# A four-layer graph network on one core: the second normalisation's place in ScalarE's order, a readout scaled while it leaves PSUM, and an earlier store of complete rows

## The chip, the core and the metric

The kernel runs on one core of a Trainium2 chip. A core has five engines that run their own instruction streams and meet only at semaphores: TensorE (PE in the profile; its weight loads are PEld), VectorE (DVE), ScalarE (ACT), GpSimd (POOL) and SyncE (SP, which here only issues transfers). The metric is the time of one execution on the device, in microseconds.

## The reference, cut to what is computed

100,000 nodes with 64 features and 50,000 edges, sorted by their target. Four layers, each on the normalised, rectified features and each added to them. The change touches the first two.

```python
def gcn_conv(x, src, dst, W, b, n_nodes):
    deg = segment_sum(ones, dst)
    dinv = where(deg > 0, rsqrt(maximum(deg, 1.0)), 0.0)
    norm = dinv[src] * dinv[dst]
    h = x @ W
    return segment_sum(h[src] * norm[:, None], dst) + b

h = maximum(layernorm(x), 0);  x = x + gcn_conv(relu(gcn_conv(h, W1, b1)), W2, b2)
h = maximum(layernorm(x), 0);  x = x + relu(layernorm(segment_sum(attention * msg, dst) + bias))
h = maximum(layernorm(x), 0);  x = x + rgcn(batch_norm(rgcn(h)))
h = maximum(layernorm(x), 0);  x = x + attention_layer(h)
```

## The kernel before

Edges lie in 49 chunks of 8 steps on 128 partitions, so that one tile of a chunk is 128 x 8 x 64 numbers. The program is a row of stages with a barrier between two of them: the structure of the edges, the nodes, `convolution(True)` (tiles `ca_...`), `convolution(False)` (tiles `cb_...`), the scores and softmax of the second layer, `weighted()` (tiles `w_...`, shown so in the profile, which leaves digits out), and the relational and attention layers. Behind a stage that sums along the edges a short `carry` adds what crosses partitions.

Within a stage every engine runs its own loop over the chunks, and the order of its instructions is the order in which they are written out. `leading` interleaves a first step for chunk k+1 with a second for chunk k, and `skewed` gives VectorE its round: `front(c+1)`, `middle(c)`, `back(c+1)`, `finish(c-1)`. Tiles that have two buffers alternate with the chunk; `ready` waits until a chunk's data is there, `free` waits until the buffer's last user, two chunks ago, is done.

In the second convolution a round goes like this. GpSimd gathers eight columns of `cb_g` (L811). VectorE's `front` copies the chunk's columns of `slots` to `cb_cur` (L1429) and makes `cb_x` and `cb_h` (L1432 to L1437). TensorE turns `cb_h` (L1381), multiplies the chunk before it into `cb_m_ps` (L1391), and passes 1,024 columns of node rows through `cb_o_ps` (L1400, L352). ScalarE's `product` copies `cb_ht`, `cb_m` (L1343) and the node rows `cb_ny` (L1358) out of PSUM, and then does `next_norm` for the chunk two before: the squares `cb_usq` of the centred result `cb_u` (L1043) and, when VectorE has summed them to `cb_uvar` (L1047), the root `cb_usd` (L1051). VectorE's `finish` then makes `cb_h_next` from it (L1449), sums `cb_m` along the steps into `cb_s` (L1508), scales that by 1/sqrt(degree) of the target (L1490), adds the bias (L1492) and the node's own row `cb_target` (L1494) to get the readout `cb_y`, and centres it to `cb_u`. SP issues, for each chunk, the loads of `cb_nx` and `cb_target` and the stores of `cb_y`, `cb_ny` (to `x_kept`) and `cb_h_next`.

In the first convolution ScalarE's turn is: `ca_sq`, `ca_sd`, `ca_usq` of the newer chunk, then `ca_ht`, `ca_m`, eight pieces of `ca_kept` (L1351) and `ca_usd` of the older one. VectorE's `front` makes the switch `ca_off` (L1423) ahead of the copy `ca_x` (L1425), and before it waits until `ca_kept`, the user of that buffer, is done.

In `weighted()` VectorE's `front` multiplies `w_m` by the attention and sums it (`w_s`), and its `middle` finishes the rows of the chunk before, `w_full` (L2067). SP runs `streamed`: in the step of chunk n it loads `w_m` of n, stores `w_s` of n-1 and loads `w_base` of n-1 (`early`), and stores `w_full` of n-4 (`late`).

Of the kernel before, what the change touches and what calls it, by code (L numbers as in the profile page):

```python
# [20 lines left out]
ALU = mybir.AluOpType  # L21
# [4 lines left out]
D = 64  # L26
# [199 lines left out]
def build(nc, A, out):  # L226
# [33 lines left out]
    with top:  # L260
# [779 lines left out]
        def squares(act, x, sq, centred, squared, c):  # L1040

            ready(act, centred, c)
            nc.scalar.activation(sq, x, ACT.Square).then_inc(squared[c.k], 1)  # L1043
# [166 lines left out]
        def convolution(first):  # L1210
# [3 lines left out]
            with ctx:  # L1214
# [106 lines left out]
                def _(act):  # L1321
                    def norm(c):
                        if first:
                            squares(act, x[c.k][:, :, :], sq[c.k][:, :, :], centred, squared, c)
                            deviation(act, var[c.k][:, :], sd[c.k][:, :], summed, rooted, c)
                            squares(act, u[c.k][:, :, :], usq[c.k][:, :, :], ucentred, usquared, c)

# [3 lines left out]
                    def next_norm(c):  # L1331
                        squares(act, u[c.k][:, :, :], usq[c.k][:, :, :], ucentred, usquared, c)
                        next_root(c)

                    def product(c):
# [3 lines left out]
                        nc.scalar.activation(ht[c.k][:, :], t_ps[c.k][:, :], ACT.Copy).then_inc(ht_ready[c.k], 1)  # L1339

                        ready(act, m_made, c)
                        free(act, s_ready, c)
                        nc.scalar.activation(m[c.k][:, :, :], m_ps[c.k][:, :].rearrange("p (t d) -> p t d", d=D),  # L1343
                                             ACT.Copy).then_inc(m_ready[c.k], 1)
                        if first:
# [7 lines left out]
                            last.then_inc(kept_ready[c.k], 1)  # L1353
                            next_root(c)
                        else:
                            ready(act, n_made, c)
                            free(act, ny_out, c, 16)
                            nc.scalar.activation(ny[c.k][:, :, :], o_ps[c.k][:, :].rearrange("p (t d) -> p t d", d=D),  # L1358
                                                 ACT.Copy).then_inc(ny_ready[c.k], 1)
                            if not (isinstance(c.half, int) and c.half == 0):  # L1360
                                next_norm(at(c.half - 1, c.k))
                    leading(act, CH, norm, product)
# [44 lines left out]
                def _(dve):  # L1407
# [5 lines left out]
                    def front(c):  # L1413
                        ready(dve, gathered, c, 16 * T)
                        if first:
# [5 lines left out]
                                                    g[c.k][:, :, D + 1]))  # L1421
                            free(dve, kept_ready, c)
                            dve.tensor_scalar(off[c.k][:, :], g[c.k][:, :, D + 1], 0.0, None,  # L1423
                                              ALU.is_equal).then_inc(off_ready[c.k], 1)
                            st.link(dve.tensor_copy(x[c.k][:, :, :], g[c.k][:, :, 0:D]))  # L1425
                            dve.sem_inc(used[c.k], 1)
                            centre(dve, st, x[c.k][:, :, :], mean[c.k][:, :], T, centred, c)
                        else:
                            st.link(dve.tensor_copy(cur[c.k][:, :, :],  # L1429
                                                    slots[:, bass.ds(c.index, 1), :, :].rearrange("p o s t -> p (o s) t")))  # L1430
# [45 lines left out]
                    def finish(c):  # L1476
# [11 lines left out]
                        if not first:  # L1488

                            st.link(dve.tensor_tensor(y[c.k][:, :, :], s[c.k][:, :, :], bc(fcur[:, DINV_DST, :], T),  # L1490
                                                      ALU.mult))
                            st.link(dve.tensor_tensor(y[c.k][:, :, :], y[c.k][:, :, :], rb(B2_L0, T), ALU.add))  # L1492
                            ready(dve, xd_in, c, 16)
                            st.link(dve.tensor_tensor(y[c.k][:, :, :], y[c.k][:, :, :], target[c.k][:, :, :], ALU.add))  # L1494
# [21 lines left out]
        def carry(tag, raw, table=None, more=None, stats=False, base=None):  # L1516
# [3 lines left out]
            with ctx:  # L1520
# [53 lines left out]
                def _(dve):  # L1574
# [6 lines left out]
                    dve.wait_ge(got, 32 if base is not None else 16)  # L1581
                    if more == "scaled":

                        st.link(dve.scalar_tensor_tensor(lead[:, :], carried[:, :], slots[:, 0, DINV_DST, 0:1],
                                                         lead[:, :], ALU.mult, ALU.add))
                    else:
                        st.link(dve.tensor_tensor(lead[:, :], lead[:, :], carried[:, :], ALU.add))
                    if more is not None:
# [391 lines left out]
        def weighted():  # L1980
            ctx = ExitStack()
            with ctx:
# [22 lines left out]
                def _(sp):  # L2005
# [4 lines left out]
                    def early(c):  # L2010
                        ready(sp, s_ready, c)
                        sp.dma_start(edge_cols(rows(raw1), c), s[c.k][:, :, :]).then_inc(s_out[c.k], 16)
                        free(sp, y_ready, c)
                        sp.dma_start(base[c.k][:, :, :], edge_cols(rows(x1d), c)).then_inc(base_in[c.k], 16)

                    def late(c):
                        ready(sp, y_ready, c)
                        sp.dma_start(edge_cols(rows(x2), c), full[c.k][:, :, :]).then_inc(y_out[c.k], 16)
                    streamed(sp, CH, loads, early, late)
                    for k in range(2):  # L2020
# [926 lines left out]
```

## Time and profile before

| | us |
|---|---|
| runs: median of three | 6634.92 |
| runs: lowest and highest | 6623.7 and 6676.22 |
| the profiled execution, its own time | 6672.99 |
| span of the profiled execution | 6671.3 |
| busy in the span: VectorE | 4719.6 (71%) |
| TensorE | 3701.0 (55%) |
| GpSimd | 3187.8 (48%) |
| ScalarE | 1974.2 (30%) |

The profile is of one execution. A busy share is a mean over stages with different limits, so the stage that an edit touches is read by itself: first its length and each engine's busy time, then which wait ends last in a round. In the rows below, a time behind `|` in a group of instructions is what the engine stood idle ahead of it, and the name behind `<-` is what ended that. In a timeline the first two numbers are the start and the duration in microseconds, and a bracket holds the idle time ahead.

### The profile page before, as it was taken

The page shows a single profiled execution, that of the slowest core. Times are in us where ns is not written, and L with a number is a line of the kernel's source. Part 1 is how long each engine was busy: PE and PEld are TensorE (multiplying, and loading weights), DVE is VectorE, ACT ScalarE, POOL GpSimd, SP SyncE. Part 2 cuts the span into 40 slices and gives each one's busy share as a digit, 9 for nine tenths or more (in the row PEclk, how much of TensorE's full clock was granted, in tenths as well). Part 3 has the DMA queues.
Part 4 walks back from the last instruction along what each step waited for, and adds up shares of the span by engine and source line. Part 5 has one row for each costly group of instructions (what it writes and reads, how often), then busy time and mean ns, then how long its engine had stood idle before and what let it go on. Part 6 is the DMA issues. An engine that isn't in the chain of part 4 may idle for free. (4 is left out here: it accounts for less than half of the span.)

```text
span 6671.3 us, 83190 instructions
## 1 busy us (share of the span) xinstructions
PE 3701.0 (55%) x20524; PEld 2961.9 (44%) x20547; DVE 4719.6 (71%) x10001; ACT 1974.2 (30%) x4181; POOL 3187.8 (48%) x3171
## 2 busy tenths in 40 slices
PE   6425545543333345999800038888688985444443
PEld 3212222221111115999800037777488985444442
DVE  9868867774444445777777758888567776888886
ACT  0013323331111112444322223333233332444443
POOL 7424456655333324555200034444255554777776
PEclk8656655555555556888755559999777777666665
DMA  1136633324333333434223346666499995343342
GB/s 54 31 104 188 187 103 94 89 91 98 101 101 105 102 99 74 94 87 91 54 74 99 98 92 123 125 125 126 94 222 253 248 248 140 108 108 108 109 108 72
DMA packets 518233, 771.74 MB, mean 116 GB/s; under 512 B 191131, under 2 KB 210053, under 8 KB 518150
## 3 DMA queue, kind: packets, MB, share of 16 engines
q1 hardware_dynamic: 412430, 670.05, 29.6%
q0 software_dynamic: 101024, 99.79, 15.8%
q10 hardware_dynamic: 4696, 1.07, 0.1%
q14 instruction: 65, 0.53, 0.0%
q8 instruction: 18, 0.29, 0.0%
HBM read 426.51 MB, written 348.28 MB: 116 GB/s over the span
## 5 line engine op out<-in xcount | busy, mean ns | idle before, releaser
L811 POOL DMA_INDIRECT cb_g<-sum0a,last_i x392 | 389.8, 994 | 549.4 <-DVEq L1433 440.3
L811 POOL DMA_INDIRECT ra_g<-x,last_i x392 | 374.8, 956 | 422.2 <-DVEq L2367 312.4
L811 POOL DMA_INDIRECT rb_g<-sum2a,last_i x392 | 408.1, 1041 | 310.9 <-DVEq L2367 179.3
L811 POOL DMA_INDIRECT a_g<-h,last_i x392 | 385.9, 984 | 317.5 <-DVEq L1834 207.4
L1875 PE MATMUL rb_m_ps<-wrel,rb_by_rel 128*128 128x64 f32 x3136 | 486.3, 333 | 68.5 <-DVEq L2384 68.5
L1875 PEld LDWEIGHTS rb_m_ps<-wrel,rb_by_rel 128*128 128x128 f32 x3136 | 480.8, 248 | 75.5 <-DVEq L2384 75.5
L811 POOL DMA_INDIRECT ca_g<-x_info,src_i x392 | 389.4, 993 | 203.2 <-issue 115.0
L822 POOL DMA_INDIRECT out<-a_y,out_i x392 | 401.6, 1025 | 138.5 <-issue 118.6
L811 POOL DMA_INDIRECT a_g<-sum2b,last_i x392 | 395.3, 1008 | 119.5 <-issue 119.5
L1875 PE MATMUL a_m_ps<-wrel,a_by_rel 128*128 128x64 f32 x3136 | 418.6, 302 | 0.0
L1875 PEld LDWEIGHTS a_m_ps<-wrel,a_by_rel 128*128 128x128 f32 x3136 | 413.0, 218 | 0.0
L1381 PE MATMUL cb_t_ps<-ident,cb_h 128*128 128x128 f32 x196 | 54.6, 434 | 617.6 <-DVE cb_h L1437 617.6
L1875 PE MATMUL ra_m_ps<-wrel,ra_by_rel 128*128 128x64 f32 x3136 | 368.6, 280 | 0.0
L1875 PEld LDWEIGHTS ra_m_ps<-wrel,ra_by_rel 128*128 128x128 f32 x3136 | 367.2, 198 | 0.0
L2678 PE MATMUL a_t_ps<-ident,a_h 128*128 128x128 f32 x392 | 96.5, 427 | 478.0 <-DVEq L2786 478.0
L811 POOL DMA_INDIRECT nf_got<-in_x,idx_j x196 | 223.9, 1142 | 275.8 <-DMA xd<-nf_got 190.8
L1047 DVE TENSOR_REDUCE cb_uvar<-cb_usq 128x8 f32<-128x512 f32 x49 | 33.6, 686 | 428.9 <-ACT cb_usq L1043 428.9
L1381 PEld LDWEIGHTS cb_t_ps<-ident,cb_h 128*128 128x128 f32 x196 | 35.0, 217 | 644.7 <-DVE cb_h L1437 644.7
L1164 PE MATMUL nf_z_ps<-nf_ht,wblock 128*128 128x512 f32 x196 | 182.7, 1086 | 235.1 <-ACT nf_ht L1141 235.1
L816 POOL DMA_INDIRECT lead<-raw,lead_idx x1 | 1.0, 1006 | 652.3 <-DVE c_extra L1578 652.3
L1869 DVE SCALAR_TENSOR_TENSOR rb_by_rel<-rb_types,relid,rb_hst 128x1024 f32<-128x1024 bf16 x196 | 240.7, 1289 | 95.8 <-ACT rb_hst L2247 67.5
L389 PE MATMUL c_t_ps<-ident,turn 128*128 128x128 f32 x2 | 1.0, 476 | 550.8 <-DVEq L379 550.8
(622 smaller groups left out, 10956.5 us busy)
## 6 DMA issues: line engine op xcount, KB each, us to landing
x_info<-nf_x SPq DMA_DIRECT2D x48, 528.0 KB, 2.7
z_nodes<-nf_z SPq DMA_DIRECT2D x49, 512.0 KB, 3.0
rb_nz<-z_nodes SPq DMA_DIRECT2D x49, 512.0 KB, 13.2
nf_x<-in_x SPq DMA_DIRECT2D x48, 512.0 KB
cb_nx<-in_x SPq DMA_DIRECT2D x48, 512.0 KB
x_kept<-cb_ny SPq DMA_DIRECT2D x48, 512.0 KB, 3.7
rb_nx<-x_kept SPq DMA_DIRECT2D x48, 512.0 KB, 9.5
out<-rb_ny SPq DMA_DIRECT2D x48, 512.0 KB, 7.6
```

What stands on the lines that cost most here:

```text
L389: nc.tensor.transpose(result[:, 0:P], turn[:, :], ident[:, :]).then_inc(turned, 1)
L811: return pool.indirect_dma_start(out=tile, out_offset=None, in_=dram_t, in_offset=bass.IndirectOffsetOnAxis(ap=idx, axis=0))
L816: return pool.indirect_dma_start(out=tile, out_offset=None, in_=dram_t, in_offset=bass.IndirectOffsetOnAxis(ap=idx, axis=0), bounds_check= ...
L822: return pool.indirect_dma_start(out=dram_t, out_offset=bass.IndirectOffsetOnAxis(ap=idx, axis=0), in_=tile, in_offset=None, bounds_check= ...
L1047: dve.reduce_sum(var, sq, AX.X).then_inc(summed[c.k], 1)
L1164: last = nc.tensor.matmul(z_ps[c.k][:, j * 512:(j + 1) * 512], wblock[:, ROOT1, :], ht[c.k][:, j * 512:(j + 1) * 512], start=True, stop=True)
L1381: last = nc.tensor.transpose(t_ps[c.k][:, j * P:(j + 1) * P], h[c.k][:, 2 * j:2 * j + 2, :].rearrange("p t d -> p (t d)"), ident[:, :])
L1869: st.mark(dve.scalar_tensor_tensor(by_rel[:, rr, :], types[:, :], relid[:, rr:rr + 1], turned[:, :], ALU.is_equal, ALU.mult))
L1875: last = nc.tensor.matmul(m_ps[:, t * D:(t + 1) * D], by_rel[:, rr, t * P:(t + 1) * P], wrel[:, which, rr, :], start=(rr == 0), stop=(rr = ...
L2678: last = nc.tensor.transpose(t_ps[:, t * P:(t + 1) * P], h[c.k][:, t, :, :].rearrange("p a d -> p (a d)"), ident[:, :])
```

## The change

In the second convolution `next_norm` (squares, then root) of the chunk two before moves from the end of ScalarE's turn to the place behind `cb_ht`. `cb_m` leaves PSUM in eight pieces, each scaled by `cb_cur`'s column of 1/sqrt(degree), so that VectorE's scaling of the readout (L1490) goes; since `cb_cur` is now read later, `front` waits for `cb_m` of two chunks ago before it overwrites it. The carry behind this stage adds without the scale. In the first convolution the squares `ca_usq` move from the third place of ScalarE's turn to its end, and VectorE makes `ca_off` behind the centring, from `ca_cur` and not from `ca_g`. In `weighted()` the store of `w_full` moves from `late` to the end of `early`: in the step of chunk n it is now that of n-2 and was that of n-4.

```diff
@@ ScalarE of both convolutions
                     def norm(c):
                         if first:
                             squares(act, x[c.k][:, :, :], sq[c.k][:, :, :], centred, squared, c)
                             deviation(act, var[c.k][:, :], sd[c.k][:, :], summed, rooted, c)
-                            squares(act, u[c.k][:, :, :], usq[c.k][:, :, :], ucentred, usquared, c)
+                            if isinstance(c.index, int) and c.index == 0:
+                                next_squares(c)
+
+                    def next_squares(c):
+                        squares(act, u[c.k][:, :, :], usq[c.k][:, :, :], ucentred, usquared, c)
                     def next_norm(c):
-                        squares(act, u[c.k][:, :, :], usq[c.k][:, :, :], ucentred, usquared, c)
+                        next_squares(c)
                         next_root(c)
                     def product(c):
                         nc.scalar.activation(ht[c.k][:, :], t_ps[c.k][:, :], ACT.Copy).then_inc(ht_ready[c.k], 1)
+                        if not first and not (isinstance(c.half, int) and c.half == 0):
+                            next_norm(at(c.half - 1, c.k))
                         ready(act, m_made, c)
                         free(act, s_ready, c)
-                        nc.scalar.activation(m[c.k][:, :, :], m_ps[c.k][:, :].rearrange("p (t d) -> p t d", d=D),
-                                             ACT.Copy).then_inc(m_ready[c.k], 1)
+                        if first:
+                            nc.scalar.activation(m[c.k][:, :, :], m_ps[c.k][:, :].rearrange("p (t d) -> p t d", d=D),
+                                                 ACT.Copy).then_inc(m_ready[c.k], 1)
+                        else:
+                            for t in range(T):
+                                last = nc.scalar.activation(m[c.k][:, t, :], m_ps[c.k][:, t * D:(t + 1) * D], ACT.Copy,
+                                                            scale=cur[c.k][:, DINV_DST, t:t + 1])
+                            last.then_inc(m_ready[c.k], 1)
                             next_root(c)
+                            if not (isinstance(c.index, int) and c.index == CH - 1):
+                                next_squares(at(c.half, c.k + 1))
...
-                            if not (isinstance(c.half, int) and c.half == 0):
-                                next_norm(at(c.half - 1, c.k))
@@ VectorE of both convolutions
-                            free(dve, kept_ready, c)
-                            dve.tensor_scalar(off[c.k][:, :], g[c.k][:, :, D + 1], 0.0, None,
-                                              ALU.is_equal).then_inc(off_ready[c.k], 1)
                             st.link(dve.tensor_copy(x[c.k][:, :, :], g[c.k][:, :, 0:D]))
                             dve.sem_inc(used[c.k], 1)
                             centre(dve, st, x[c.k][:, :, :], mean[c.k][:, :], T, centred, c)
+                            free(dve, kept_ready, c)
+                            dve.tensor_scalar(off[c.k][:, :], cur[c.k][:, DINV_SRC, :], 0.0, None,
+                                              ALU.is_equal).then_inc(off_ready[c.k], 1)
                         else:
+                            free(dve, m_ready, c)
...
-                            st.link(dve.tensor_tensor(y[c.k][:, :, :], s[c.k][:, :, :], bc(fcur[:, DINV_DST, :], T),
-                                                      ALU.mult))
-                            st.link(dve.tensor_tensor(y[c.k][:, :, :], y[c.k][:, :, :], rb(B2_L0, T), ALU.add))
+                            st.link(dve.tensor_tensor(y[c.k][:, :, :], s[c.k][:, :, :], rb(B2_L0, T), ALU.add))
@@ carry
-                    if more == "scaled":
-
-                        st.link(dve.scalar_tensor_tensor(lead[:, :], carried[:, :], slots[:, 0, DINV_DST, 0:1],
-                                                         lead[:, :], ALU.mult, ALU.add))
-                    else:
-                        st.link(dve.tensor_tensor(lead[:, :], lead[:, :], carried[:, :], ALU.add))
+                    st.link(dve.tensor_tensor(lead[:, :], lead[:, :], carried[:, :], ALU.add))
@@ SP of weighted()
                         sp.dma_start(base[c.k][:, :, :], edge_cols(rows(x1d), c)).then_inc(base_in[c.k], 16)
-
-                    def late(c):
+                        if not (isinstance(c.index, int) and c.index == 0):
+                            store(prev(c))
+
+                    def store(c):
                         ready(sp, y_ready, c)
                         sp.dma_start(edge_cols(rows(x2), c), full[c.k][:, :, :]).then_inc(y_out[c.k], 16)
-                    streamed(sp, CH, loads, early, late)
+                    streamed(sp, CH, loads, early, lambda c: None)
+                    store(at(CH // 2, 0))
```

How the order of instructions changes at three places follows. First ScalarE in the loop of the second convolution, one chunk's turn at the end of the loop body, before:

```order
L1339 ACTIVATE cb_ht<-cb_t_ps 128x512
L1343 ACTIVATE cb_m<-cb_m_ps 128x512
L1358 ACTIVATE cb_ny<-cb_o_ps 128x1024
L1043 ACTIVATE cb_usq<-cb_u 128x512
L1051 ACTIVATE cb_usd<-cb_uvar,eps 128x8
L101 REGISTER_ALU
L101 COMPARE_AND_BRANCH
```

The same turn of the change:

```order
L1343 ACTIVATE cb_ht<-cb_t_ps 128x512
L1043 ACTIVATE cb_usq<-cb_u 128x512
L1051 ACTIVATE cb_usd<-cb_uvar,eps 128x8
L1354 ACTIVATE cb_m<-cb_m_ps,cb_cur 128x64 x8
L1372 ACTIVATE cb_ny<-cb_o_ps 128x1024
L101 REGISTER_ALU
L101 COMPARE_AND_BRANCH
```

The squares and the root have moved ahead of the two copies that wait for TensorE, and `cb_m` is eight pieces. Second, VectorE's `front` in the loop of the first convolution, with the instruction that follows it, before:

```order
L1418 COPY last_i<-ca_g 128x8
L1419 COPY ca_cur<-ca_g 128x8
L1420 COPY slots<-ca_g 128x8
L1423 TENSOR_SCALAR ca_off<-ca_g 128x8
L1425 COPY ca_x<-ca_g 128x512
L1669 TENSOR_REDUCE ca_mean<-ca_x 128x8
L1670 SCALAR_TENSOR_TENSOR ca_x<-ca_mean,ca_x 128x512
L1443 RECIPROCAL ca_umean<-ca_usd 128x8
```

And of the change:

```order
L1430 COPY last_i<-ca_g 128x8
L1431 COPY ca_cur<-ca_g 128x8
L1432 COPY slots<-ca_g 128x8
L1434 COPY ca_x<-ca_g 128x512
L1675 TENSOR_REDUCE ca_mean<-ca_x 128x8
L1676 SCALAR_TENSOR_TENSOR ca_x<-ca_mean,ca_x 128x512
L1438 TENSOR_SCALAR ca_off<-ca_cur 128x8
L1456 RECIPROCAL ca_umean<-ca_usd 128x8
```

`ca_off`, the instruction with the wait for `ca_kept`, has moved behind the copy and the centring.

Third, SP in the last steps of the weighted sum, before (`raw` and `x` are the tables that `w_s` and `w_full` are stored to):

```order
L2008 DMA w_m<-msg 128x512
L2012 DMA raw<-w_s 128x512
L2014 DMA w_base<-x1d 128x512
L2018 DMA x<-w_full 128x512
L2012 DMA raw<-w_s 128x512
L2014 DMA w_base<-x1d 128x512
L2018 DMA x<-w_full 128x512 x4
```

And of the change:

```order
L2014 DMA w_m<-msg 128x512
L2018 DMA raw<-w_s 128x512
L2020 DMA w_base<-x1d 128x512
L2026 DMA x<-w_full 128x512
L2018 DMA raw<-w_s 128x512
L2020 DMA w_base<-x1d 128x512
L2026 DMA x<-w_full 128x512 x2
```

The rows look alike in a step, but four stores of `w_full` are left for the end before and two now: each has moved two chunks ahead in SP's order.

## Rows read from the trace of the kernel before

**Rows 1.** Busy time by stretch: length, engines (instructions), PEclk, DMA share, GB/s.
```profile
1513.00:2530.00 1017.00, 372.17 (x1078) 183.80 (x1078) 477.02 (x1031) 146.13 (x245) 389.75 (x392) 0.58 0.38 101
...
5000.00:5580.00 580.00, 504.78 (x3370) 498.49 (x3369) 413.16 (x708) 191.29 (x425) 293.48 (x281) 0.75 0.90 240
```
**Rows 2.** Tile cb_y, first pass: ns min/median/max, first and last start.
```profile
L1490 DVE TENSOR_TENSOR cb_y<-cb_s,cb_fcur x49: 691/692/693, 1550.8 to 2518.1; 128x512 f32<-128x512 f32 x49
```
**Rows 3.** The page's groups, second convolution: busy us, mean ns, idle before, releaser.
```profile
L811 POOL DMA_INDIRECT cb_g<-sum0a,last_i x392 | 389.8, 994 | 549.4 <-DVEq L1433 440.3
...
L1047 DVE TENSOR_REDUCE cb_uvar<-cb_usq 128x8 f32<-128x512 f32 x49 | 33.6, 686 | 428.9 <-ACT cb_usq L1043 428.9
```
**Rows 4.** Timeline of one round in the middle of the second convolution.
```profile
1986.26 0.69 DVE L1670 SCALAR_TENSOR_TENSOR cb_u<-cb_umean,cb_y 128x512 f32<-128x512 f32 x1
...
1988.67 0.69 DVE L1437 SCALAR_TENSOR_TENSOR cb_h<-cb_x,cb_cur 128x512 f32<-128x512 f32 x1
...
1996.82 1.02 ACT L1358 ACTIVATE cb_ny<-cb_o_ps 128x1024 f32<-128x1024 f32 x1 [3.95 <-PE cb_o_ps L352]
...
1997.74 0.62 ACT L1043 ACTIVATE cb_usq<-cb_u 128x512 f32<-128x512 f32 x1
1998.39 0.69 DVE L1047 TENSOR_REDUCE cb_uvar<-cb_usq 128x8 f32<-128x512 f32 x1 [9.03 <-ACT cb_usq L1043]
...
1999.56 0.60 ACT L1339 ACTIVATE cb_ht<-cb_t_ps 128x512 f32<-128x512 f32 x1
...
2003.42 0.69 DVE L1490 TENSOR_TENSOR cb_y<-cb_s,cb_fcur 128x512 f32<-128x512 f32 x1
2004.15 0.69 DVE L1492 TENSOR_TENSOR cb_y<-cb_y,row 128x512 f32<-128x512 f32 x1
...
2008.96 0.69 DVE L1437 SCALAR_TENSOR_TENSOR cb_h<-cb_x,cb_cur 128x512 f32<-128x512 f32 x1
```
**Rows 5.** Gathers: two in the second convolution's head (timeline), two groups elsewhere.
```profile
1547.69 1.26 POOL L811 DMA_INDIRECT cb_g<-sum0a,last_i  x1 [0.31 <-issue]
...
1549.25 0.94 POOL L811 DMA_INDIRECT cb_g<-sum0a,last_i  x1 [0.30 <-issue]
...
L822 POOL DMA_INDIRECT out<-a_y,out_i x392 | 401.6, 1025 | 138.5 <-issue 118.6 <-DVEq L2804 20.0
...
L811 POOL DMA_INDIRECT nf_got<-in_x,idx_j x196 | 223.9, 1142 | 275.8 <-DMA xd<-nf_got 190.8 <-issue 45.7 <-POOLq L281 39.2
```
**Rows 6.** Timeline early in the second convolution: a slower TensorE burst's two ends.
```profile
1578.72 0.69 DVE L1437 SCALAR_TENSOR_TENSOR cb_h<-cb_x,cb_cur 128x512 f32<-128x512 f32 x1
...
1588.82 1.02 ACT L1358 ACTIVATE cb_ny<-cb_o_ps 128x1024 f32<-128x1024 f32 x1 [5.89 <-PE cb_o_ps L352]
```
**Rows 7.** First convolution: a row of tile ca_x, two groups, and ca_kept's timeline.
```profile
L1425 DVE COPY ca_x<-ca_g x49: 410/420/673, 924.3 to 1480.5; 128x512 f32<-128x512 f32 x49
...
L1423 DVE TENSOR_SCALAR ca_off<-ca_g 128x8 f32<-128x8 f32 x49 | 8.4, 171 | 68.2 <-ACT ca_kept L1351 68.2
...
L811 POOL DMA_INDIRECT ca_g<-x_info,src_i x392 | 389.4, 993 | 203.2 <-issue 115.0 <-PE ca_o_ps L352 52.9 <-POOLq L281 35.3
...
1210.72 1.74 ACT L1351 ACTIVATE ca_kept<-ca_o_ps,ca_off 128x64 f32<-128x64 f32 x8
```
**Rows 8.** The weighted sum: one group, and the timeline of a round.
```profile
L2067 DVE SCALAR_TENSOR_TENSOR w_full<-w_y,w_base 128x512 f32<-128x512 f32 x49 | 33.9, 693 | 43.6 <-DMA x<-w_full 43.5
...
3646.11 0.35 SPq L2018 DMA_DIRECT2D x<-w_full  x1
...
3649.26 0.69 DVE L2067 SCALAR_TENSOR_TENSOR w_full<-w_y,w_base 128x512 f32<-128x512 f32 x1 [1.01 <-DMA x<-w_full]
...
3651.63 0.69 DVE L2052 TENSOR_TENSOR w_am<-w_m,w_cur 128x512 f32<-128x512 f32 x1
```
**Rows 9.** The page's DMA issues: count, KB each, us from issue to landing.
```profile
rb_nz<-z_nodes SPq DMA_DIRECT2D x49, 512.0 KB, 13.2
...
x_kept<-cb_ny SPq DMA_DIRECT2D x48, 512.0 KB, 3.7
```

## The prediction

> **What bounds the kernel now.** I read the page's costliest groups first, then the busy time by stretch, then one chunk of each changed stage in order of time. The kernel is a row of stages with barriers between them, so each stage is judged alone. The stretches to compare are the second convolution (its tiles are named `cb_...`), 1017 us with VectorE busy for 477 and the DMA engines at 0.38, and a later stage that moves 240 GB/s at 0.90 [rows 1]. Nothing is busy half of the second convolution. Its 49 chunks come every 20.15 us: the first scaling of the readout starts at 1550.8, the last at 2518.1, and 967.3 / 48 = 20.15 [rows 2].
>
> What fills a chunk is one wait. The variance of the second normalisation (`cb_uvar`) stood 428.9 us waiting for its squares `cb_usq` [rows 3]. The chunk in order of time shows why [rows 4]. VectorE ends `cb_h` at 1988.67 + 0.69 = 1989.36. Only then can TensorE turn that chunk, multiply the chunk before it and send the node rows through PSUM; ScalarE copies those rows to `cb_ny` at 1996.82, and in ScalarE's order the squares stand behind that copy, at 1997.74. The reader should see that these squares belong to a chunk whose input `cb_u` was complete at 1986.26 + 0.69 = 1986.95, 10.8 us earlier. They wait for nothing but their place in the queue, and VectorE waits 9.03 us for them.
>
> **Part 1, the second convolution.** The squares and the root of chunk c-2 now stand behind `cb_ht` of chunk c and ahead of `cb_m`. Put the end of VectorE's `cb_h` at 0. The `cb_ny` copy that still precedes `cb_ht` starts at 1996.82 - 1989.36 = 7.46, and the squares start 0.92 later [rows 4]. So in the new order `cb_ht` (0.60) runs from about 8.4 to 9.0 and the squares (0.62) end near 9.7. VectorE asks for them when its own next `cb_h` ends.
>
> How long VectorE needs for one round is read from the same rows: from the variance at 1998.39 to the end of the next `cb_h`, 2008.96 + 0.69 = 2009.65, is 11.26 us, with the small waits for the root inside it. The change removes one of the three passes over the readout (the one at 2003.42, whose successor starts 0.73 later), so a round is 11.26 - 0.73 = 10.53 us [rows 4]. Squares at 9.7 are then in time by 0.8 us, and the round is VectorE's own.
>
> GpSimd comes close to that. A gather takes 0.994 us on average and 0.30 passes before the next [rows 3, 5]; eight make 8 x 1.294 = 10.35 us. Beside a busy VectorE some take 1.26 instead of 0.95 [rows 5]; VectorE will now be busy throughout, so I add one such stretch, 0.31, which gives 10.66. The upper bound is the worst stage mean, 1.142 us in the node stage [rows 5]: 8 x 1.442 = 11.54. The lower bound of the round is VectorE's 10.53. I take 10.7, nearer the low end, because the gathers of the last stages beside a busy VectorE average 1.025 [rows 5], or 10.6 per chunk. Saved: 48 x (20.15 - 10.7) = **454 us** (413 to 462 between the two bounds).
>
> The other edits of this part cost nothing as long as their cover holds. The scaled `cb_m` is eight instructions instead of one of 0.60; eight like it (`ca_kept`) take 1.74 together [rows 7], so 1.14 more of ScalarE, which is idle there until `cb_ny`; the sum along the rows that reads `cb_m` comes a round later. Without that cover it would be 49 x 1.14 = 56 us. VectorE's new wait, for `cb_m` of two chunks ago before it overwrites `cb_cur`, is met a round early. Behind it in VectorE's queue stand the copy, `cb_x` and `cb_h`, and TensorE waits for `cb_h`; no row prices a wait that is already met, so I bound it by 0 and by the 0.15 that separates dependent passes, and take 0; the upper end is 7 us in the stage. The carry's one instruction is nothing.
>
> **Part 2, the first convolution.** Its chunks come every (1480.5 - 924.3) / 48 = 11.59 us [rows 7]. VectorE stands 68.2 us before `ca_off` until ScalarE's `ca_kept` ends, with the copy `ca_x`, the mean and the centring queued behind it [rows 7], 1.4 us a chunk. Now `ca_off` comes behind the centring, about 0.42 + 2 x 0.69 = 1.8 us later [rows 4, 7], and `ca_kept` is then done. What is late next is GpSimd: its gathers here average 0.993 [rows 7], 10.35 us with the gaps, and it stops for TensorE besides, in sum 52.9 us [rows 7]; 11.59 - 52.9/48 = 10.49 is its own pace. The squares at the end of ScalarE's turn follow the root directly, and VectorE, which waits for that root too, has a whole pass (0.69) to do before it asks for them, so they are hidden; uncovered they would be 0.62 a chunk [rows 4], 30 us. I take 10.65 per chunk: 48 x 0.94 = **45 us**, between 20 (a stretch of 0.31 on two more gathers) and 53.
>
> **Part 3, the weighted sum.** VectorE waits 43.5 us in all for the landing of the complete rows `w_full` [rows 8]: the store of two chunks ago is issued at 3646.11, and the pass that reuses the buffer waits 1.01 us, until 3649.26. Issued in the step in which the rows are made, the store has a whole chunk to land. SP now waits for those rows before it loads `w_m`; that load, the next in its queue, moves behind the end of the pass, 3649.26 + 0.69, to about 3650. The front at 3651.63 still uses an earlier load, and this one is wanted a whole round after that [rows 8], so it is hidden as long as it lands within 11 us; a `w_m` later than that would stop VectorE at every front. I take **43 us**, between 30 and 46.
>
> **The sum.** 454 + 45 + 43 = 542. The profiled execution took 6672.99 us, which gives 6131. It lies 38 above the median of the runs, 6634.92, and near their slowest; from the median the sum gives 6093. I say 6105, nearer the median.
>
> **Rivals.** (a) *GpSimd becomes the bound, and slower than forecast.* The one price that I cannot read is a gather beside a VectorE that never rests. If every gather were held for one whole VectorE pass, 0.947 + 0.30 + 0.69 each, a chunk would take 8 x 1.94 = 15.5 us: 48 x 4.65 = 223 saved, and 6673 - 223 - 88 = 6362. Against it: in the head of this stage, with VectorE at work, one gather takes 1.26 and its neighbour 0.94 [rows 5]. The Trainium skill, "SBUF — State Buffer", section "Who interferes with whom", says that a VectorE instruction with two SBUF inputs and a GpSimd instruction that reads SBUF shut each other out for the whole instruction; by that rule this rival is the forecast. The rows show a stretch of 0.31 now and then, so the trace agrees with the direction and not with so large a sum.
>
> (b) *TensorE and ScalarE become the loop.* Early in the stage the same burst takes longer: from the end of `cb_h`, 1578.72 + 0.69, to `cb_ny` at 1588.82 are 9.41 us instead of 7.46 [rows 6]; the granted clock of the stage is 0.58 [rows 1], a mixture of its two levels. The squares would end at 9.41 + 0.92 + 0.60 + 0.62, about 11.6, and since they are needed a round later, two rounds make 11.6 + 10.5: 11.1 each, 434 saved, 6151. For it: TensorE's bursts come closer together, which can move that clock either way.
>
> (c) *The waits of parts 2 and 3 return elsewhere* (GpSimd in the one, `w_m` or `w_base` in the other): 88 less, 6219.
>
> (d) *Slower than before, by transfers.* `cb_ny` of a chunk needs the store `x_kept` of two chunks earlier to have landed. The store goes out behind the readout, some 9 us into a round (an estimate from the order of the round); from it to the end of the `cb_h` three rounds on stand the landing L, the copy 1.0, `cb_ht` and the squares 1.2 and VectorE's 10.5, so three rounds are 21.7 + L. Today L is 3.7; the stage at 0.90 has 13.2 [rows 9], which would give 11.6 a round. The bytes come twice as fast as now, 101 GB/s [rows 1]. It turns into a loss where a round exceeds 20.15 + 88/48 = 21.98 us, that is L = 44 us; at L = 50 a round is 23.9 and the time 6673 + 48 x 3.75 - 88 = 6765. Nothing in the trace lands so late.
>
> **How the numbers follow.** Forecast 0.74 (own range 6060 to 6150), (a) 0.09, (b) 0.09, (c) 0.05, (d) 0.03. Above the forecast lie (b) and (c), within 6220 on the profiled time's own scale; (a) reaches from 6172 (the mean 1.142, 413 saved) to 6362, and only its far half is left out. Below, the best bounds, 462 + 53 + 46 = 561 from the lowest run, 6623.7, give 6063. I say 6050 to 6205. A measurement of this kernel tells about 1%, 66 us, from no change; every case but (d) is beyond that on the fast side: faster 0.96, within 1% 0.01, slower 0.03.
>
> **What would show each step.** In the profile after: the second convolution 454 us shorter, about 563; no long wait of `cb_uvar`; chunks 10.7 apart, with GpSimd's gaps before `cb_g` gone and its gathers near 1.0; `ca_off` without idle time and the first convolution 45 us shorter; `w_full` without a wait and that stage 43 shorter. Gathers of 1.3 and more would show (a), squares that end after the next `cb_h` (b), a wait of `cb_ny` for `x_kept` (d). A new VectorE wait in any of the three loops would make the prediction wrong there.

## The result and the profile after

| us | before | after |
|---|---|---|
| median of the runs | 6647.92 (four, 6623.7 to 6676.22) | 6236.32 (four, 6221.4 to 6256.14) |
| the profiled execution | 6672.99 | 6256.14 |
| its span | 6671.3 | 6254.4 |

The ratio is 0.9381, with a 95% interval of 0.9332 to 0.9431: the kernel is 6.2% faster. The forecast was 6105, with a range up to 6205, so the time lies 31 us above the range and some 130 above the forecast. What is missing is in one place. These are the three stages after, first by stretch, in the order first convolution, second convolution, weighted sum (columns as in [rows 1]):

```profile
912.00:1451.00 539.00, 306.08 (x833) 161.54 (x833) 414.30 (x1227) 211.26 (x686) 387.01 (x392) 0.50 0.36 96
1460.00:2137.00 677.00, 394.21 (x1078) 185.60 (x1078) 444.21 (x985) 200.68 (x588) 396.99 (x392) 0.59 0.85 152
2980.00:3460.00 480.00, 0.47 (x1) 0.18 (x1) 397.19 (x890) 145.74 (x491) 0.58 (x1) 0.50 0.33 107
```

and then by one tile of each, which answers to [rows 2] and [rows 7]:

```profile
L1434 DVE COPY ca_x<-ca_g x49: 419/420/652, 925.1 to 1427.1; 128x512 f32<-128x512 f32 x49
...
L1503 DVE TENSOR_TENSOR cb_y<-cb_s,row x49: 691/691/693, 1497.3 to 2121.8; 128x512 f32<-128x512 f32 x49
...
L2076 DVE SCALAR_TENSOR_TENSOR w_full<-w_y,w_base x49: 691/691/693, 2997.9 to 3454.5; 128x512 f32<-128x512 f32 x49
```

From the first to the last start of a tile is 48 rounds. The first convolution went from 556.2 to 502.0 us (10.46 a chunk), 54 saved, where 45 was forecast. The weighted sum went from 499.0 (3398.9 to 3897.9 before) to 456.6, 42.4 saved, where 43 was. The second convolution went from 967.3 to 624.5: 13.01 a round and 343 saved, where 10.7 and 454 were. The sum of the three is 439; the span fell by 417. What is missing there is one stage that the change doesn't touch: the last tile of the second relational stage (`rb_y`) ran over 687.2 us in the execution before and over 711.9 in this one, 25 more. In the runs further down that leave this stage alone it took from 696 to 704.

```profile
L2410 DVE TENSOR_TENSOR rb_y<-rb_s,row x49: 691/692/694, 4874.0 to 5561.2; 128x512 f32<-128x512 f32 x49
...
L2419 DVE TENSOR_TENSOR rb_y<-rb_s,row x49: 691/691/694, 4435.4 to 5147.3; 128x512 f32<-128x512 f32 x49
```

The profile after still names what the round waits for. First the groups of VectorE, which answer to [rows 3] and [rows 7] (busy, mean ns | idle before, releaser):

```profile
L1047 DVE TENSOR_REDUCE cb_uvar<-cb_usq 128x8 f32<-128x512 f32 x49 | 33.5, 683 | 97.4 <-ACT cb_usq L1043 97.4
...
L1438 DVE TENSOR_SCALAR ca_off<-ca_cur 128x8 f32<-128x8 f32 x49 | 8.4, 172 | 0.0
...
L1430 DVE COPY last_i<-ca_g 128x8 int32 (+1 forms) x49 | 8.9, 182 | 67.5 <-DMA ca_g<-x_info,src_i 67.5
```

The wait of `cb_uvar` fell from 428.9 us to 97.4, but it is not gone. What ends it stands in the list of waits of 350 us in the middle of the second convolution, 27 rounds (total, times, longest):

```profile
ACT cb_ny L1372 <- DMA x_kept<-cb_ny: 132.3, 15, 15.4
...
DVE cb_uvar L1047 <- ACT cb_usq L1043: 64.5, 18, 10.5
POOL cb_g L811 <- DVEq L1446: 62.9, 22, 11.1
```

The new wait is at the head: ScalarE can't overwrite `cb_ny`, because the store of that buffer to `x_kept` has not landed. `cb_ht` and the squares stand behind that copy. In these 27 rounds it waited for the store 15 times. The timeline shows it:

```profile
1742.63 0.47 SPq L1289 DMA_DIRECT2D x_kept<-cb_ny  x1
...
1753.22 1.74 ACT L1354 ACTIVATE cb_m<-cb_m_ps,cb_cur 128x64 f32<-128x64 f32 x8 [0.60 <-PE cb_m_ps L1403]
...
1761.52 1.02 ACT L1372 ACTIVATE cb_ny<-cb_o_ps 128x1024 f32<-128x1024 f32 x1 [6.55 <-DMA x_kept<-cb_ny]
...
1786.11 0.33 SPq L1289 DMA_DIRECT2D x_kept<-cb_ny  x1
...
1797.78 1.02 ACT L1372 ACTIVATE cb_ny<-cb_o_ps 128x1024 f32<-128x1024 f32 x1 [8.40 <-DMA x_kept<-cb_ny]
...
1799.17 0.63 ACT L1043 ACTIVATE cb_usq<-cb_u 128x512 f32<-128x512 f32 x1
1799.83 0.69 DVE L1047 TENSOR_REDUCE cb_uvar<-cb_usq 128x8 f32<-128x512 f32 x1 [3.50 <-ACT cb_usq L1043]
```

The buffers alternate, and the store issued at 1742.63 frees the copy at 1761.52: 18.9 us. The one issued at 1786.11 frees the copy at 1797.78: 11.7 us. Before, these stores landed in 3.7 [rows 9].

Last the transfers. The first fence is 500 us of this stage after, the second 860 us of it before (packets, MB and share of the 16 DMA engines by queue; q0 carries the gathers, q1 all other loads and stores):

```profile
DMA packets 37516, 80.72 MB, mean 161 GB/s; under 512 B 7982, under 2 KB 7982, under 8 KB 37514
...
q0 software_dynamic: 9811, 10.06, 51.5%
q1 hardware_dynamic: 27703, 70.64, 39.3%
...
x1d<-cb_y SPq DMA_DIRECT2D x38, 256.0 KB, 7.0
...
cb_g<-sum0a,last_i POOLq DMA_INDIRECT x308, 7.8
```

```profile
DMA packets 41017, 88.24 MB, mean 103 GB/s; under 512 B 8736, under 2 KB 8736, under 8 KB 41013
...
q1 hardware_dynamic: 30261, 77.17, 25.6%
q0 software_dynamic: 10752, 11.03, 12.0%
```

The gathers carry an eighth of the bytes and hold the DMA engines for half of the time. By packet, share x 16 engines x stretch / packets: 0.12 x 16 x 860 / 10752 = 0.15 us before and 0.515 x 16 x 500 / 9811 = 0.42 after. The other queue's packets take 0.116 and 0.113, so they have stayed as they were. These are means over all packets that the profile counts, and half of the gathers' packets carry 4 bytes and take 9 ns. The other half carry 2 KB, eight rows of 256 bytes. Taken alone, packet by packet from the traces, these took 299 ns before and 831 after, while 2 KB packets of the other queue took 99 and 90. The expectations below speak of these 2 KB packets (830 and 297). So the DMA engines are not full of bytes; something stretches the gathers, and the other transfers land late: `x1d` in 7.0 us, where it took 2.0 before.

What distinguishes these gathers is which rows they read. The second convolution gathers from `sum0a` the sum of each edge's source node. A node without an incoming edge has no sum, and its index points to one zero row behind the table, number EP. In these inputs 0.65 of the nodes are such (worked out from the reference, which draws a target as 100,000 times the square of a uniform number), and so about 0.65 of all gathered rows are the same 256 bytes of memory. The first convolution gathers by the node's own number instead. Three theories stood against each other. **The repeated row** (A in the expectations): reads of one row queue up, and their wait holds the DMA engines. **Full engines** (B): with a faster round there is simply more to move. **The order** (C): the store `x_kept` stands too late in SP's queue.

### The profile page after: what moved, and what is told of

It is laid out like the page before. It is cut to its first block and busy times, and to the rows that moved or that the text cites. A ratio compares the mean times of both kernels' runs of the same rounds, so it can differ in the third digit from the quotient of the medians.

```text
span 6254.4 us, 83488 instructions
## 1 busy us (share of the span) xinstructions
PE 3739.7 (60%) x20547; PEld 2966.4 (47%) x20547; DVE 4685.6 (75%) x9952; ACT 2019.1 (32%) x4524; POOL 3190.2 (51%) x3171
## 5 line engine op out<-in xcount | busy, mean ns | idle before, releaser
L1881 PE MATMUL a_m_ps<-wrel,a_by_rel 128*128 128x64 f32 x3136 | 405.4, 296 | 0.0
L1881 PEld LDWEIGHTS a_m_ps<-wrel,a_by_rel 128*128 128x128 f32 x3136 | 399.9, 212 | 0.0
L2687 PEld LDWEIGHTS a_t_ps<-ident,a_h 128*128 128x128 f32 x392 | 76.1, 221 | 492.6 <-DVEq L2795 492.6
L1875 DVE SCALAR_TENSOR_TENSOR a_by_rel<-a_types,relid,a_ts_ps 128x1024 f32<-128x1024 bf16 x196 | 238.0, 1277 | 69.9 <-PE a_td_ps L1802 58.2
L1875 DVE SCALAR_TENSOR_TENSOR ra_by_rel<-ra_types,relid,ra_ts_ps 128x1024 f32<-128x1024 bf16 x196 | 237.6, 1273 | 8.4 <-PE ra_td_ps L2308 8.4
```

Of the source, the lines that this page charges most:

```text
L1875: st.mark(dve.scalar_tensor_tensor(by_rel[:, rr, :], types[:, :], relid[:, rr:rr + 1], turned[:, :], ALU.is_equal, ALU.mult))
L1881: last = nc.tensor.matmul(m_ps[:, t * D:(t + 1) * D], by_rel[:, rr, t * P:(t + 1) * P], wrel[:, which, rr, :], start=(rr == 0), stop=(rr = ...
L2687: last = nc.tensor.transpose(t_ps[:, t * P:(t + 1) * P], h[c.k][:, t, :, :].rearrange("p a d -> p (a d)"), ident[:, :])
```

## The experiments

**One edit of the first convolution alone.** Before, with only `ca_off` moved.

```diff
-                            free(dve, kept_ready, c)
-                            dve.tensor_scalar(off[c.k][:, :], g[c.k][:, :, D + 1], 0.0, None,
-                                              ALU.is_equal).then_inc(off_ready[c.k], 1)
...
+                            free(dve, kept_ready, c)
+                            dve.tensor_scalar(off[c.k][:, :], cur[c.k][:, DINV_SRC, :], 0.0, None,
+                                              ALU.is_equal).then_inc(off_ready[c.k], 1)
```

> The kernel before with one edit alone: ca_off behind the centring in the first convolution. The theory of part 2 says that the wait ahead of ca_off was the whole loss there and that the squares' new place gives nothing: the first convolution, 592 us before and 539 after the whole change, falls to 535 to 550. The rival, that the squares' place in ScalarE's turn gave it, says 585 to 592. The other stages stay as they were before (second convolution near 1017).

The copy `ca_x` and the switch `ca_off` in this run:

```profile
L1422 DVE COPY ca_x<-ca_g x49: 416/420/599, 925.4 to 1427.4; 128x512 f32<-128x512 f32 x49
...
L1426 DVE TENSOR_SCALAR ca_off<-ca_cur 128x8 f32<-128x8 f32 x49 | 8.4, 171 | 0.0
L1418 DVE COPY last_i<-ca_g 128x8 int32 (+1 forms) x49 | 8.8, 179 | 68.4 <-DMA ca_g<-x_info,src_i 68.4
```

502.0 us from the first to the last, the same as with the whole change; as a stretch, from 912 to 1451, the stage takes 539, as expected. The place of `ca_off` is worth all 54 us of this stage, and the move of the squares there adds nothing to it. The 68.2 us that VectorE stood ahead of `ca_off` [rows 7] are gone. Ahead of `last_i` it now stands 68.4 us for the gathers' landing, where the kernel before stood 51.5, of which 22.4 for that landing: the stage runs at the pace of GpSimd's gathers. The whole execution took 6630.67 beside 6626.77 of the kernel before. One execution of each can't tell 54 us, since the kernel before ranged from 6623.7 to 6676.22, and `rb_y` alone ran over 704.3 us here. The stage has to be read by itself.

**Take the repeated row away.** After, with the second convolution gathering by a list without repeats.

```diff
-                                   (src_i if first else last_i)[:, e:e + 1]).then_inc(gathered[c.k], 16)
+                                   (src_i if first else idx_i)[:, e:e + 1]).then_inc(gathered[c.k], 16)
```

> The changed kernel, with the second convolution's gathers reading one distinct row of the same table each (row = place of the edge) instead of the row that the edge's source points to; its result is another one, the traffic has the same bytes, packets and instructions. About 65 of 100 edges have a source without incoming edges, and all of these point to one and the same zero row. Theory A (that one row is read one after the other and holds the transfer engines): gather packets fall from 830 ns to 180 to 300, their share of the engines from 0.51 to below 0.25, the round from 13.0 to 10.5 to 11.0 us, the stage from 677 to 555 to 580. Theory B (twice the bytes per microsecond are too many, whatever rows they are from): round and stage unchanged, 12.7 to 13.3 us and 660 to 690. Theory C (the store to x_kept goes out too late in SP's order) also says unchanged.

```profile
L1503 DVE TENSOR_TENSOR cb_y<-cb_s,row x49: 691/691/693, 1496.4 to 2017.2; 128x512 f32<-128x512 f32 x49
```

The round is 520.8 / 48 = 10.85 us. Transfers in 380 us of the middle:

```profile
DMA packets 34198, 73.46 MB, mean 193 GB/s; under 512 B 7300, under 2 KB 7300, under 8 KB 34196
...
q1 hardware_dynamic: 25189, 64.19, 50.4%
q0 software_dynamic: 9007, 9.25, 11.5%
```

More bytes move than after (193 against 161 GB/s), in a smaller share of the engines' time (0.62 against 0.90), and neither `x_kept` nor the squares are waited for. The 2 KB gather packets took 146 ns, even below the 180 to 300 expected. The theory of engines full of bytes falls.

**Only the repeated row.** After, with every gather of the second convolution reading row EP.

```diff
+                    st.mark(dve.memset(one_i[:, :], EP))
...
-                                   (src_i if first else last_i)[:, e:e + 1]).then_inc(gathered[c.k], 16)
+                                   (src_i[:, e:e + 1] if first else one_i[:, :])).then_inc(gathered[c.k], 16)
```

> The changed kernel, with all gathers of the second convolution reading the one zero row; its result is another one, bytes, packets and instructions are the same. Theory A: the reads of one row rise from 65 to 100 in 100, their hold on the engines from 6.7 us a round to about 10, so the round rises to 15 to 17 us and the stage from 677 to 780 to 880. Theories B and C: unchanged, 660 to 690.

```profile
L1505 DVE TENSOR_TENSOR cb_y<-cb_s,row x49: 691/691/692, 1510.2 to 2336.5; 128x512 f32<-128x512 f32 x49
```

17.21 us a round, a little beyond what was expected, and 1,457 ns for a 2 KB gather packet. The theory of the repeated row has its second point: the same instructions, the same bytes, and 6.4 us more a round than with distinct rows. The transfers and ScalarE's wait in it:

```profile
q0 software_dynamic: 5555, 5.70, 67.0%
q1 hardware_dynamic: 15602, 39.70, 29.1%
```

```profile
ACT cb_ny L1374 <- DMA x_kept<-cb_ny: 228.7, 19, 21.2
```

**Store earlier.** After, with `x_kept` of a chunk stored behind the load of `cb_nx`, not behind the readout.

```diff
+                                keep(at(c.half - 1, c.k))
+                    def keep(c):
+                        ready(sp, ny_ready, c)
+                        sp.dma_start(nodes_of(x_kept, c), ny[c.k][0:parts(c), :, :]).then_inc(ny_out[c.k], 16)
...
-                            ready(sp, ny_ready, c)
-                            sp.dma_start(nodes_of(x_kept, c), ny[c.k][0:parts(c), :, :]).then_inc(ny_out[c.k], 16)
```

> The changed kernel with one further edit: SP stores ny to x_kept directly behind the load of nx, some 10 us sooner than now, so that its landing has a round more. Theory C: the wait of cb_ny for x_kept goes and the round falls from 13.0 to 10.5 to 11.0, the stage from 677 to 555 to 580. Theory A and theory B (the engines are the bound): the wait of cb_ny gets shorter or goes, but another takes its place; the round stays between 12 and 13, the stage between 630 and 680.

```profile
L1509 DVE TENSOR_TENSOR cb_y<-cb_s,row x49: 691/691/719, 1499.5 to 2113.8; 128x512 f32<-128x512 f32 x49
```

12.80 us a round instead of 13.01. The wait that the trace named is all but gone, 2.9 us in 350, but others stand in its place:

```profile
ACT cb_usd L1051 <- DVE cb_uvar L1047: 74.9, 28, 6.5
...
POOL cb_g L811 <- DVEq L1452: 51.1, 20, 8.5
DVE cb_s L1525 <- DMA x1d<-cb_y: 48.6, 12, 8.3
```

The theory of the order falls: the late landings remain, and whichever buffer is tightest shows them. The gathers hold the engines here too:

```profile
q0 software_dynamic: 7637, 7.84, 54.1%
```

This run also speaks against TensorE's clock as the reason. In 380 us of the stage's middle, the granted clock, the DMA share and the GB/s (the last three columns) were, in this order, for after, for this run and for the remedy that follows:

```profile
1600.00:1980.00 380.00, 236.06 (x645) 111.46 (x646) 263.76 (x585) 119.20 (x349) 236.93 (x234) 0.59 0.90 161
...
1600.00:1980.00 380.00, 223.04 (x660) 112.47 (x660) 268.52 (x598) 123.86 (x360) 244.72 (x240) 0.66 0.94 164
...
1600.00:1980.00 380.00, 256.96 (x779) 132.30 (x780) 318.11 (x708) 144.99 (x424) 288.73 (x284) 0.68 0.60 197
```

Each of these clocks is a mixture of the two levels, 1.2 and 2.4 GHz. With 0.66 granted the round was still 12.80, close to the 13.01 at 0.59, while the remedy's is 10.76 at 0.68.

**A remedy: many zero rows.** After, with 128 zero rows behind the table, and an index that adds the partition's number for nodes without an edge.

```diff
-        return dram(name, (EP + 1, D))
+        return dram(name, (EP + P, D))
...
-                        sp.dma_start(t[EP:EP + 1, :], zero[:, :]).then_inc(stored, 16)
+                        sp.dma_start(t[EP:EP + P, :], zero[:, :]).then_inc(stored, 16)
...
+                    st.link(dve.tensor_scalar(gone[:, :], has[:, :], -1.0, 1.0, ALU.mult, ALU.add))
+                    st.link(dve.scalar_tensor_tensor(inner[:, :], gone[:, :], lane_f[:, :], inner[:, :],
+                                                     ALU.mult, ALU.add))
```

> The changed kernel with the zero row that stands for nodes without incoming edges laid out 128 times, in neighbouring rows of each table, and each such node's index pointing to the copy of its own partition. The reads of one row become reads of 128 rows; the result is the reference's. Theory A: the second convolution falls to what distinct rows gave, a round of 10.7 to 11.2 (stage 570 to 600, after 677), gather packets below 300 ns; four later stages gather by the same list and their packets (600 to 640 ns in the relational stages) fall too. Time 6236 - 100 = 6136 without any gain of the later stages, down to 6050 if the second relational stage, where the transfer engines are at 0.90, gives 1 to 2 us a chunk. The rival (128 neighbouring rows hold each other as one row does): no change, 6220 to 6260, packets near 800.

The median is 6046.02 us (6037.06 to 6064.4) beside 6658.36 of the kernel before: 0.9083, with an interval of 0.9059 to 0.9108, a few microseconds below the 6050 expected at best. That is the fastest of the versions run, about 190 us below the change as it is. Three stages that gather such rows show it:

```profile
L1511 DVE TENSOR_TENSOR cb_y<-cb_s,row x49: 691/691/693, 1498.6 to 2015.3; 128x512 f32<-128x512 f32 x49
...
L1773 ACT ACTIVATE a_hst<-a_types,relrow x49: 1142/1142/1147, 2072.7 to 2739.3; 8x1024 f32<-8x1024 bf16 x49
...
L2427 DVE TENSOR_TENSOR rb_y<-rb_s,row x49: 691/691/693, 4274.2 to 4930.4; 128x512 f32<-128x512 f32 x49
```

The second convolution takes 10.76 a round (108 us less than after); the stage of `a_hst`, the scores of the second layer, 666.6 instead of 702.4; `rb_y` 656.2 instead of 711.9. Two more stages gather by the same list and did not gain: the first relational stage (`ra_pair` 785.7, after 782.3) and the attention layer (`a_y` 997.4, after 997.0). What bounds the second convolution now is read from GpSimd's group:

```profile
L819 POOL DMA_INDIRECT cb_g<-sum0a,last_i x392 | 397.7, 1014 | 127.4 <-issue 124.1 <-POOLq L281 3.3
```

GpSimd waits for nobody any more. A gather and its gap are 1.014 + 124.1 / 392 = 1.331 us, eight of them 10.65: the chunk is its own gathers.

**Both.** The 128 rows and the earlier store.

> The kernel with 128 zero rows and besides the early store to x_kept. With the engines free again the store's place costs nothing: second convolution within 10 us of the kernel with 128 rows alone. If a wait for x_kept is left there it goes, and the stage is 20 us or more shorter.

`cb_y` runs from 1499.4 to 2016.6, 10.78 a round, and the one execution took 6062.51. With the rows spread, the store's place is worth nothing.

**The kernel before with 128 rows.** The remedy's edit on the kernel before, to see what the change is worth without the repeated row.

> The kernel before, not the changed one, with the 128 zero rows. There the round of the second convolution is set by the order of ScalarE, so theory A says that this stage stays: 48 rounds of 19.9 to 20.2, although its gather packets fall from 297 to below 250 ns. What the whole time falls by is the gain of the later stages alone, 0 to 90 us, the same as in the changed kernel with the rows beyond its 100.

The median is 6597.34 (6584.87 to 6608.59), a ratio of 0.9911 with an interval of 0.989 to 0.9931. The second convolution stays as it was, 20.12 a round, while its gathers' share of the engines halves:

```profile
L1498 DVE TENSOR_TENSOR cb_y<-cb_s,cb_fcur x49: 691/691/693, 1551.8 to 2517.6; 128x512 f32<-128x512 f32 x49
```

```profile
q0 software_dynamic: 4864, 4.99, 5.8%
```

The slow reads were there before the change and cost that stage nothing: its round, 20.12, has 9 us more than the 10.76 to 10.85 that the changed order needs. The gain of 61 us comes from other stages: `rb_y` ran over 653.7 us instead of 687.2, `a_hst` over 663.3 instead of 700.3. With the rows spread, the change is worth 6597.34 - 6046.02 = 551 us; with one row it is worth 6647.92 - 6236.32 = 412.

**Eight rows.** As the remedy, with the partition's number taken modulo 8.

```diff
+                    st.link(dve.tensor_scalar(lane_i[:, :], lane_i[:, :], 7, None, ALU.bitwise_and))
```

> As the changed kernel with 128 zero rows, but with only 8 different rows in use. If what holds the engines is that reads of one row follow each other, eight rows take the hold down to about an eighth, and the stage comes near that with 128 rows (within 20 us). If neighbouring rows hold each other, it stays near 677.

```profile
L1512 DVE TENSOR_TENSOR cb_y<-cb_s,row x49: 691/691/693, 1497.5 to 2018.1; 128x512 f32<-128x512 f32 x49
```

10.85 a round, and 6072.07 in the one execution: eight rows do nearly all that 128 do.

The runs side by side. A packet's time is share x 16 x stretch / packets, over all packets of the queue, in 860 us (before), 500 us (after) and 380 us (the others) of the stage's middle; the 2 KB gather packets alone took 299, 136, 831, 852, 1,457, 146, 125 and 129 ns from the first line to the last:

| second convolution | gathered rows that repeat | us a round | gather packet, us | other packets, us | GB/s |
|---|---|---|---|---|---|
| before | 0.65, one row | 20.15 | 0.15 | 0.116 | 103 |
| before, 128 rows | 0.65, spread | 20.12 | 0.07 | 0.116 | 100 |
| after | 0.65, one row | 13.01 | 0.42 | 0.113 | 161 |
| after, early store | 0.65, one row | 12.80 | 0.43 | 0.114 | 164 |
| after, all one row | all | 17.21 | 0.73 | 0.113 | 119 |
| after, no repeats | none | 10.85 | 0.08 | 0.122 | 193 |
| after, 8 rows | 0.65, spread | 10.85 | 0.07 | 0.120 | 194 |
| after, 128 rows | 0.65, spread | 10.76 | 0.07 | 0.118 | 197 |

## Why the prediction was wrong, step by step

**The order of ScalarE (part 1): right in its mechanism, wrong in what comes next.** The squares left the queue behind `cb_ny`, and their wait fell by three quarters. The eight scaled pieces of `cb_m` took the 1.74 us forecast and are hidden, since the kernel with spread rows has them too and runs at 10.76.

**The round of 10.7 is the term that was mis-sized:** it measured 13.01, 111 us over 48 rounds, outside the bounds of 10.53 and 11.54. Those bounds came from VectorE's passes and GpSimd's gathers, and these were priced rightly: take the repeated row away and the round is 10.76 to 10.85. What they left out was that the transfers, too, had to keep up.

**The step that failed is in rival (d).** It named the wait, `cb_ny` for the landing of `x_kept`, and the rule, three rounds = 21.7 + L. With the measured round this rule asks for L = 3 x 13.01 - 21.7 = 17.3 us, and the two landings in the timeline above, 18.9 and 11.7, lie on either side of it. No run tests the rule itself beyond that. But (d) was written as a loss only, with 0.03, from L = 44 on. Its gradual form, a late landing that costs a part of the gain, had no term in the sum and no chance of its own, although at 13.2 it already gave a round of 11.6, outside the bounds for the round (its time, some 45 us above the forecast, the range still held). And 13.2 was taken as the worst because another stage with full engines showed it, while "the bytes come twice as fast" counted bytes alone. The engines' share rose from 0.38 [rows 1] to 0.90 on 161 GB/s, where a kernel without the repeated row moves 193 at 0.62. The trace of before had a hint: the 2 KB gather packets of this stage took 299 ns, where those of the first convolution, which gathers by the node's own number, took 179 and 2 KB packets of the other queue 99. In the stage that gave the 13.2, which reads the repeated row too, they took 592. The Trainium skill, "Perfetto Trace Analysis", section "Identifying the Most-Contended Engine", calls occupancy misleading for the 16 DMA engines and asks for HBM utilization in its place. These runs agree, 0.90 busy at 161 GB/s being the slower case.

**Part 2: right in its reason, 9 us too small.** `ca_off` was the wait, and GpSimd came next, at 10.46 a chunk, the 10.49 that was worked out as its own pace; the 0.16 added for care wasn't needed. By the prediction's own sign, a new VectorE wait in a loop, this part would count as wrong, since the wait for the gathers' landing ahead of `last_i` grew from 22.4 to 67.5 us. It only marks the next bound, so the sign was too strict. **Part 3: right**, 42.4 for 43: the wait of `w_full` is gone, `w_base` shows none and `w_m` 1.9 us.

**Rival (a), GpSimd held by VectorE's ports, did not happen.** With rows spread VectorE is busy for 318 of 380 us and a gather takes 1.014 on average, against 0.994 before [rows 3]. The rule of the Trainium skill, "SBUF — State Buffer", section "Who interferes with whom", from which whole VectorE passes were added to every gather, is about a GpSimd instruction that reads SBUF; the same section infers that descriptor generation needs the write interface, which a `tensor_tensor` leaves free. The trace agrees with this second remark: 0.02 us on the mean. **(b)** did not either: with rows spread, VectorE waited 2.8 us for the squares in 300, at a granted clock of 0.68. **(c)** is out by parts 2 and 3.

**The range** reached up only by these rivals, so it ended at 6205. The starting point also mattered: 6105 was set between two scales, 6131 from the profiled execution and 6093 from the median. On the profiled scale the shortfall is 6256 - 6131 = 125: the 111 above and the 25 of `rb_y`, less what part 2 gained more.

What stays open is where on the way the reads of one row queue, since no run looks past the DMA engines. How the queue scales can be estimated: if a round of 17.21 with 1,024 reads of one row is that row's own pace, a read takes 16.8 ns, and 0.65 of 1,024 take 11.2 us. That hides in a round of 20.15 and exceeds one of 10.7. It does not give 13.01 by itself: how the queue at the row and the other transfers add up to that stays open too.

## What to carry to other kernels

Where a gather has a default row (zeros, padding, a missing neighbour), count how often it is read: here 0.65 of the reads went to one row, and spreading them over 8 to 128 copies made this kernel 3% faster still. When a stage is about to run twice as fast, price its transfers like any engine, by time per packet and queue, since a part of a busy share can be waiting and not bytes: spreading the rows took the share from 0.37 to 0.31 in the kernel before, and from 0.90 to 0.60, with more bytes, in the one after. If the trace names one late store, look at whether all landings are late before its place is changed: moving this store brought 0.2 us a round, mending the cause 2.2.

## What the runs showed of the hardware that was not expected

Gathers of 256-byte rows from one address slow each other down while the other packets keep their own time (0.113 to 0.122 us on the mean). A 2 KB gather packet took 125 to 146 ns where the rows differ or are spread, 299 and 831 where 0.65 of them are the same (at 20 and 13 us a round) and 1,457 where all are. Other transfers land late beside them: `x1d` in 7.0 us after, 4.3 with eight rows at a faster round, 2.0 before. Eight copies of the row were enough to make the effect all but vanish.
